# Routed tokens: scattered batch by batch into fixed row ranges of their expert, blocks loaded by address that write the output themselves

## What was changed

Each expert now has a fixed range of CAPR rows in `rows_by_expert`. The place of a token in it is known as soon as its own batch is routed, so each batch is ranked (`r_ranks`, `slots`) and scattered (`scatter(b)`) in its own iteration. A row has 260 columns: the residual rows themselves (not yet normalised), the factor and offset of the layer norm, the gate, and the token's number. A block is loaded from a row address held in a register (`blocks`, `load_block`), normalised by ScalarE, turned and multiplied, with the expert's bias as one more product; VectorE multiplies by the gate and adds the residual, and GpSimd scatters the result to the output by token number. Rows past an expert's tokens come out of zero-filled rows whose number is out of bounds, and are not written. `sorted_y`, the gathers, the gate transposes and bias products of the first six batches, and the final sums are gone. The hidden rows are normalised by ScalarE, not VectorE. The logits come out with tokens on the partitions, without a transpose. All dense units are placed in iteration 9 and behind it. The context's halves use three buffers, not eight; GpSimd and VectorE set up a few more constants.

```diff
     NU = TH * EP
     HR = 8
 
+    CW = D + 4
+    C_RS, C_NB, C_GATE, C_ID = D, D + 1, D + 2, D + 3
+    CAPR = P + NS * P
+    U0 = CAPR // P
+    EARLY = 5
+
     es = ExitStack()
-    scr_h = nc.dram_tensor("sorted_h", [NB * P, D], F32).ap()
-    scr_y = nc.dram_tensor("sorted_y", [NB * P, D], F32).ap()
+    rows_d = nc.dram_tensor("rows_by_expert", [E * CAPR, CW], F32).ap()
+    out_rows = out.rearrange("b t d -> (b t) d")
...
-            sp.wait_ge(s("c_dve"), 3)
-            sp.dma_start(scr_h.rearrange("(p n) d -> p n d", p=P),
-                         zer[:, :].unsqueeze(1).to_broadcast([P, NB, D])).then_inc(s("d_z"), 16)
+            sp.dma_start(ebn[0:1, :, :], expert_b.rearrange("(o e) d -> o e d", o=1)).then_inc(s("d_eb"), 16)
+            sp.dma_start(ebn[32:33, :, :], expert_b.rearrange("(o e) d -> o e d", o=1)).then_inc(s("d_eb"), 16)
+            sp.wait_ge(s("c_dve"), 2)
+            sp.dma_start(rows_d.rearrange("(e r) d -> r e d", e=E)[0:P],
+                         zer[:, :].unsqueeze(1).to_broadcast([P, E, CW])).then_inc(s("d_z"), 16)
             sp.wait_ge(s("g_e"), EP)
...
             def load_block(j):
                 if j >= HR:
-                    sp.wait_ge(s("p_bT"), j - HR + 1)
-                sp.dma_start(hb[:, j % HR, :], scr_h[j * P:(j + 1) * P, :]).then_inc(s(f"d_hb{j % HR}"), 16)
-
-            def store_block(j):
-                sp.wait_ge(s("a_y"), j + 1)
-                sp.dma_start(scr_y[j * P:(j + 1) * P, :], yb[:, j % HR, :]).then_inc(s(f"d_ys{j % HR}"), 16)
+                    sp.wait_ge(s(f"d_o{j % HR}"), 16 * (j // HR))
+                row = sp.value_load(ra[0:1, j:j + 1], min_val=0, max_val=E * CAPR - P)
+                sp.dma_start(hb[:, j % HR, :], rows_d[bass.ds(row, P), :]).then_inc(s(f"d_hb{j % HR}"), 16)
 
             sp.wait_ge(s("g_e"), KC * EP)
+            sp.wait_ge(s("v_be"), 2)
+            sp.wait_ge(s("d_z"), 16)
             sp.wait_ge(s("d_sc"), 16 * NS)
-            for j in range(HR):
+            for j in range(NB):
                 load_block(j)
-            for j in range(NB):
-                if j + HR < NB:
-                    load_block(j + HR)
-                store_block(j)
-            for t in list(range(NS, NT)) + list(range(NS)):
-                if t < NS:
-                    sp.wait_ge(s("v_fin"), t + 1)
-                else:
-                    sp.wait_ge(s("v_dn"), (t // TH - SB) * NU + (EP - 1) * TH + t % TH + 1)
-                sp.dma_start(out[t // TH, (t % TH) * P:(t % TH + 1) * P, :], xr[:, t // TH, t % TH, :]).then_inc(s("d_out"), 16)
-            sp.wait_ge(s("d_out"), 16 * NT)
+            for t in range(NS, NT):
+                sp.wait_ge(s("v_dn"), (t // TH - SB) * NU + (EP - 1) * TH + t % TH + 1)
+                sp.dma_start(out[t // TH, (t % TH) * P:(t % TH + 1) * P, :], xr[:, t, 0:D]).then_inc(s("d_out"), 16)
+            for i in range(HR):
+                sp.wait_ge(s(f"d_o{i}"), 16 * len([j for j in range(NB) if j % HR == i]))
+            sp.wait_ge(s("d_out"), 16 * (NT - NS))
...
             def rsqrt2(b):
                 pool.wait_ge(s("v_ve2"), b + 1)
-                if b >= 1:
-                    pool.wait_ge(s("v_hn"), b)
-                pool.tensor_tensor(rs2[:, :], ve2[:, :], mhalf[:, :], ALU.pow).then_inc(s("g_r2"), 1)
-
-            def scatter():
-                pool.wait_ge(s("v_idx"), 1)
-                pool.wait_ge(s("d_z"), 16)
-                for t in range(NS):
-                    pool.indirect_dma_start(scr_h, bass.IndirectOffsetOnAxis(ap=slot[:, t:t + 1], axis=0),
-                                            hn[:, t, :], None).then_inc(s("d_sc"), 16)
-
-            def gather():
-                for i in range(HR):
-
-                    pool.wait_ge(s(f"d_ys{i}"), 16 * len([j for j in range(NB) if j % HR == i]))
-                for t in range(NS):
-                    pool.indirect_dma_start(gy[:, t, :], None, scr_y,
-                                            bass.IndirectOffsetOnAxis(ap=slot[:, t:t + 1], axis=0)).then_inc(s(f"d_gy{t}"), 16)
+                pool.tensor_tensor(xr[:, tiles(b), C_RS], ve2[:, :], mhalf[:, :], ALU.pow).then_inc(s("g_r2"), 1)
+
+            def scatter(b):
+                if b == 0:
+                    pool.wait_ge(s("d_z"), 16)
+                pool.wait_ge(s("v_slot"), b + 1)
+                for t in range(TH * b, TH * b + TH):
+                    pool.indirect_dma_start(rows_d, bass.IndirectOffsetOnAxis(ap=slot[:, t:t + 1], axis=0),
+                                            xr[:, t, :], None).then_inc(s("d_sc"), 16)
+
+            def store_block(j):
+                pool.wait_ge(s("v_by"), j + 1)
+                pool.indirect_dma_start(out_rows, bass.IndirectOffsetOnAxis(
+                    ap=hb[:, j % HR, C_ID:C_ID + 1].bitcast(U32), axis=0), ob[:, j % HR, :], None,
+                    bounds_check=B * T - 1, oob_is_err=False).then_inc(s(f"d_o{j % HR}"), 16)
+
...
                     split_experts(n)
+                if i == 0:
+                    split_expert_bias()
+                if 0 <= i - 2 < SB:
+                    scatter(i - 2)
+                if i == B:
+                    for j in range(EARLY):
+                        store_block(j)
                 if 0 <= C < B:
                     rsqrt2(C)
-                if i - 2 == SB - 1:
-                    scatter()
-            gather()
...
-        DENSE = {B: [[], [0], [1], [2], [], [3], [4], [5]],
-                 B + 1: [[6], [], [7], [8], [9], [10], [11], [12, 13]]}
-        SUMS = {B: [[], [], [], [], [], [0, 1, 2, 3], [4], [5]],
-                B + 1: [[6], [], [7], [], [], [8, 9, 10], [11], [12, 13]]}
-        STEPS = {B: [[], [], [], [], [], [0, 1], [2, 3, 4], [5, 6, 7, 8]],
-                 B + 1: [[9, 10, 11, 12, 13], [14, 15, 16, 17], [18, 19, 20], [], [], [], [], []]}
-
...
-        LOADS = {B: [[], [0, 1], [2, 3], [4, 5], [6, 7, 8], [9, 10, 11], [12, 13], [14, 15]],
-                 B + 1: [[16, 17, 18], [], [], [], [], [], [], []]}
+            for j in range(EARLY, NB):
+                store_block(j)
+
...
+        STEPS = {B: [[], [0], [1, 2], [3, 4], [5, 6], [7, 8], [9, 10], [11, 12]],
+                 B + 1: [[13, 14], [15, 16], [17], [18], [19], [20], [], []]}
+        DENSE = {B + 1: [[], [], [0], [1], [2], [3], [4], [5]]}
+        SUMS = {B + 1: [[], [], [], [0], [1], [2], [3], [4, 5]]}
+
+
+        LOADS = {B: [[0, 1, 2], [3, 4], [5, 6], [7, 8], [9, 10], [11, 12], [13, 14], [15, 16]],
+                 B + 1: [[17, 18], [], [], [], [], [], [], []]}
...
             def c_hidden_turn(b):
-                pe.wait_ge(s("v_hn"), b + 1)
-                turn4(lambda h, k: hn[:, TH * b + h, k * P:(k + 1) * P]).then_inc(s("p_hT"), 1)
+                pe.wait_ge(s("a_hn"), b + 1)
+                turn4(lambda h, k: hn[:, h, k * P:(k + 1) * P]).then_inc(s("p_hT"), 1)
...
             def c_logits(b):
                 pe.wait_ge(s("v_hL"), b + 1)
+                if b >= 1:
+                    pe.wait_ge(s("v_lc"), b)
+                if b > SB:
+                    pe.wait_ge(s("v_acc"), b - SB)
                 hi, lo = hidden_buf(b)
-                t = three(RT[0:E, 0:T], (lambda k: rH[:, k, :], lambda k: rL[:, k, :]),
-                          (lambda k: hi[:, k, :], lambda k: lo[:, k, :]))
+                for h in range(TH):
+                    t = three(RT_LG[:, h, :], (lambda k: hi[:, k, h * P:(h + 1) * P], lambda k: lo[:, k, h * P:(h + 1) * P]),
+                              (lambda k: rH[:, k, :], lambda k: rL[:, k, :]))
                 t.then_inc(s("p_lg"), 1)
 
-            def r_turn(b):
-                pe.wait_ge(s("a_lg"), b + 1)
-                for h in range(TH):
-                    t = pe.transpose(RT[:, h * E:(h + 1) * E], lgT[:, h * P:(h + 1) * P], identf[0:E, 0:E])
-                t.then_inc(s("p_lt"), 1)
+            def r_ranks(b):
+                pe.wait_ge(s("v_oh"), b + 1)
+                if b >= 1:
+                    pe.wait_ge(s("v_slot"), b)
+                for h in range(TH):
+                    t = TH * b + h
+                    pe.matmul(RT_RK[:, h, :], utri[:, :], oh[:, t, :], start=True, stop=False)
+                    m = pe.matmul(RT_RK[:, h, :], onesb[:, :], cum[:, t, :], start=False, stop=True)
+                if b == SB - 1:
+                    m = pe.matmul(RT_TOT, onesb[:, :], cum[:, NS, :], start=True, stop=True)
+                m.then_inc(s("p_rk"), 1)
 
...
             def r_gates_turn(b):
-                pe.wait_ge(s("v_dsp"), b + 1)
+                pe.wait_ge(s("v_dsp"), b - SB + 1)
+                if b > SB:
+                    pe.wait_ge(s("v_acc"), b - SB)
                 for h in range(TH):
                     t = pe.transpose(RT[0:E, h * P:(h + 1) * P], dsp[:, b % 2, h, :], identf[:, :])
                 t.then_inc(s("p_dT"), 1)
 
             def r_bias(b):
+                pe.wait_ge(s("a_dT"), b - SB + 1)
                 for h in range(TH):
```

(171 more changed lines are left out.)

154 lines of the change are left out of this document (82 added, 72 removed).

## The program it belongs to

```python
x = x + xattn(layernorm(x), ctx)                 # 16 heads, masks, projections with biases
hs = layernorm(x).reshape(-1, 256)               # 2048 tokens
logits = hs @ router_w + router_b                # 8 experts
probs = softmax(logits); idx = argmax(probs)     # one expert per token
gate = probs[idx]
x = x + gate * (hs @ expert_w[idx] + expert_b[idx])
```

## Where the time went without the edit

| | before |
|---|---|
| time, median of 3 | 301.08 us (300.89 to 302.93) |
| the profiled execution: its own time | 296.41 us |
| its span, mean granted clock of TensorE | 294.9 us, 0.943 |
| busy: PE, DVE, ACT, POOL | 234.5, 180.5, 97.5, 103.5 us |
| POOL indirect DMA: scatter x12, gather x12 | 12.0 us, 11.9 us |
| PE busy from 276 to 283 us and from 283 to 290 us | 6.89 us, 0.00 us |

### Its profile

The page is one execution under the profiler, slowest core; times in us unless marked ns, Lnnn a source line. Parts: engine busy times, 40 slices in busy tenths (PEclk is TensorE's granted clock), DMA queues, the critical chain, the costliest instruction groups (busy, mean ns, idle before and its releaser), DMA issues.

```text
span 294.9 us, 5129 instructions
## 1 busy us (share of the span) xinstructions
PE 234.5 (80%) x1787; PEld 166.0 (56%) x1787; DVE 180.5 (61%) x548; ACT 97.5 (33%) x213; POOL 103.5 (35%) x144
## 2 busy tenths in 40 slices
PE   0357769988989979989989988978857579999930
PEld 0346537656666647656655664655525367998720
DVE  3243653466587687777777777765581368645673
ACT  4102013342633524534344344345421013562000
POOL 6571843636407404603703300000037600000671
PEclk9999995899999999999999999999995869999985
DMA  7994000040000000000000000000002243553357
GB/s 228 324 369 162 0 3 1 0 144 0 3 0 2 0 3 0 2 0 2 0 3 0 2 0 3 0 3 0 0 3 106 107 142 92 178 175 110 93 150 241
DMA packets 17672, 19.58 MB, mean 66 GB/s; under 512 B 2408, under 2 KB 16240, under 8 KB 17648
## 3 DMA queue, kind: packets, MB, share of 16 engines
q1 hardware_dynamic: 15776, 14.21, 14.9%
q0 software_dynamic: 1152, 3.15, 3.5%
q10 hardware_dynamic: 720, 1.91, 2.0%
HBM read 10.61 MB, written 8.65 MB: 65 GB/s over the span
## 4 chain that ended last, share of the span: by engine, by line
PE 61%; DVE 16%; issue 7%; DMA 5%; POOL 4%; ACT 3%; another core or an unknown queue 2%; SPq 1%; POOLq 0%; DVEq 0%
PE ps L435 24%; PE ps L515 9%; DVE nm L1034 5%; PE ps L510 5%; PE ps L441 5%; PE ps L483 5%; PE ps L488 4%; POOL hn L341 3%; PE ps L527 3%; DMA kp<-in_key_mask_dram 3%; PE ps L540 3%; DVE qL L964 2%; DMA hn<-sorted_y,slot 1%; PE ps L604 1%
## 5 line engine op out<-in xcount | busy, mean ns | idle before, releaser
L1034 DVE TENSOR_REDUCE nm<-ps 128x4 bf16<-128x480 f32 x64 | 39.0, 652 | 21.3 <-PE ps L488 21.3
L767 ACT ACTIVATE w_nat<-ps 120x512 f32<-120x512 f32 x64 | 34.7, 595 | 45.7 <-PE ps L515 45.7
L327 POOL TENSOR_TENSOR rs<-ve,mhalf 128x2 f32<-128x2 f32 x8 | 5.7, 709 | 92.0 <-DVE ve L913 92.0
L341 POOL DMA_INDIRECT hn<-sorted_y,slot x12 | 11.9, 989 | 29.7 <-DMA sorted_y<-w_nat 26.4
L483 PE MATMUL ps<-idm,tT 128*128 128x480 bf16 x64 | 20.4, 401 | 1.2 <-DVE nm L1034 1.2
L515 PE MATMUL ps<-qH,kbH 32*120 32x256 f32 x128 | 21.4, 330 | 0.0
L527 PE MATMUL ps<-w_nat,va 120*32 120x256 f32 x256 | 20.9, 390 | 0.1
L510 PE MATMUL ps<-tT,sel 128*120 128x512 bf16 x64 | 20.5, 401 | 0.0
L1090 DVE SCALAR_TENSOR_TENSOR xr<-ps,dsp,xr 128x256 f32<-128x256 f32 x32 | 15.5, 484 | 6.5 <-PE ps L435 5.0
L515 PEld LDWEIGHTS ps<-qH,kbH 32*120 32x120 f32 x128 | 11.7, 179 | 13.0 <-issue 13.0
L435 PE MATMUL ps<-cH,wH 128*128 128x120 f32 x32 | 10.8, 336 | 10.2 <-DVE cL L1112 8.3
(11 more groups left out here) (183 smaller groups left out, 659.2 us busy)
## 6 DMA issues: line engine op xcount, KB each, us to landing
sorted_h<-zer SPq DMA_DIRECT2D x1, 2432.0 KB, 13.9
e_nat<-sorted_h SPq DMA_DIRECT2D x19, 128.0 KB, 2.5
sorted_y<-w_nat SPq DMA_DIRECT2D x19, 128.0 KB, 2.0
xr<-in_x_dram SPq DMA_DIRECT2D x8, 256.0 KB, 7.6
e_nat<-in_expert_w_dram SPq DMA_DIRECT2D x2, 1024.0 KB, 7.1
out_dram<-xr SPq DMA_DIRECT2D x16, 128.0 KB
ctxs<-in_ctx_dram ACTq DMA_DIRECT2D x1, 840.0 KB, 7.3
w_nat<-in_Wk_dram ACTq DMA_DIRECT2D x1, 256.0 KB, 3.4
```

What stands on the lines that cost most here:

```text
L341: pool.indirect_dma_start(gy[:, t, :], None, scr_y, bass.IndirectOffsetOnAxis(ap=slot[:, t:t + 1], axis=0)).then_inc(s(f"d_gy{t}"), 16)
L767: act.activation(pr[:, (2 * g + rr) % PR, :, :], ST[rr][0:S, :], ACT.Exp, scale=SCALE).then_inc(s("a_exp"), 1)
L1034: v.tensor_reduce(nm[:, b % 2, h, :, 2 * r:2 * r + 2], MX[rr][:, 0:G * S].rearrange("p (c e s) -> p c e s", c=KC, e=2), AX_X, ALU.max, neg ...
```

## A guess before measuring

It took late scatters that leave TensorE idle from 221 us, and a gather tail without TensorE, to set the end. 301.1 less 11 at the end plus 6 in the middle gave 296 us, range 286 to 305.

## Measured

Slower: a run takes 25.7% more time than it did.

The kernel after the change takes 376.47 us (median of 10 runs, 370.68 to 383.89), the kernel before 300.87 us (median of 10, 295.41 to 302.93). The ratio is 1.257, with a 95% interval of 1.239 to 1.275: slower by a quarter, and far outside the predicted range of 286 to 305 us. Ratios compare only the executions within 1.5% of their kernel's fastest, while a median is taken over all of them, so the two can differ a little. The profiled execution of the kernel after took 383.99 us, one of its longer ones; its span is 382.3 us.

The account below looks back on a forecast made before the run.

Parts of the forecast that it names:

- The wait itself: Middle iterations: two scatter issues on GpSimd before rsqrt2 make the turn of the hidden rows come about 3.5 us later.
- net plus 1.2 us in each of five iterations, 6 us: Middle iterations: the hidden turn's 3.5 us delay less about 2.3 us regained on TensorE, adding 6 us to the time.
- strongest contrary case: Middle iterations: full 3.5 us wait each, nothing regained, TensorE's clock falls behind each wait: 308 us; slower by over 1%, 0.20.
- What was to be regained: Middle iterations: TensorE no longer waits for dsp and omits gate transposes and bias products, about 2.3 us each.
- minus 11 us: End of the kernel: blocks fill TensorE's gaps and the gathers go, so the span ends near 283.5 us, 11 us less.
- the shorter end: Tail: without gathers, TensorE stops near 279 us instead of 283 and the span ends 4.5 us behind it.
- near 226: Block stage: with ten of twelve tiles scattered earlier, blocks can start near 226 us.
- The products for the bias: Block stage: the 19 added products for the bias cost TensorE an estimated 3 us.
- the 7 us of gaps: From 221 us on: early blocks fill 7 of the 7.7 us in which TensorE is idle.

## Looking back

### Why the prediction was wrong

**The main cause.** The kernel spends 212 us of its span with TensorE at half clock, where before it spent 25. The change brings TensorE's idle and thin time together at one place of each iteration, ahead of the turn of the hidden rows. Three parts do it, and undoing them one after the other gave: rsqrt2 issued before the two scatters, 376.5 to 352.4 us; the hidden rows normalised by VectorE instead of ScalarE, to 311.7 us; the logits in their old form, to 303.8 us. The kernel before took 299.8 us. That idle TensorE time at this place brings the half clock is shown by two runs: a delay of two idle GpSimd operations, the only edit to the kernel before, made it 337.7 us although the wait for the hidden rows grew by only 16 us; and two sets of products done twice inside the waits brought the changed kernel with rsqrt2 first from 352.4 to 324.1 us.

**The wait itself was forecast well, in part by luck.** The prediction put the delay of the hidden turn at 3.5 us per iteration, because GpSimd issues two scatters before rsqrt2. The trace shows waits of 3.4 to 4.3 us in six iterations, and with one of 1.31 us ahead of all scatters 24.3 us in all. But with rsqrt2 issued before the scatters 1.31 us of wait stay in these iterations too, which come from ScalarE and not from the scatters.

**The step that failed: "net plus 1.2 us in each of five iterations, 6 us".** It priced idle time at its own length. The hidden turn of batch 6, behind these iterations, comes 70.9 us later than before, not 6. Between 70 us and the end are 188 us of half clock, in which four turning products take 1.09 us instead of 0.63. The prediction had the half clock as its strongest contrary case, but gave it no price of its own: its 308 us are 301.1 less the 11 us won at the end plus five bare waits of 3.5 us (307.6). Here the half clock lasts 10 to 31 us at a time, and between the hidden turns of batches 2 and 3 it holds for 31 of 38 us. In the Trainium skill, "TensorE: Matmul & The Clock Gate", section "HAM oscillation — how this bites in real kernels", a kernel loses clock in every round behind its waits and pays each time. This trace agrees in part: of its eight falls behind 70 us seven come at a hidden turn that waited, three of them before the long wait, and the eighth (325.5 us) among the blocks.

**ScalarE's part was not seen.** The prediction took the move of the normalisation to ScalarE as free. ScalarE needs 0.59 us for a tile where VectorE needed 0.41, and it gets to it only behind the copy of the maxima, which waits for TensorE. With rsqrt2 early the turn still waited 1.31 us, and with the 1.03 us for the slots 2.3 us of 3.2 were idle. This move, and not the scatter order, is worth the larger share: 41 us against 24 in the order in which they were undone, for 8 us of waits against 13. The other order was not run, and the shares may depend on it.

**What was to be regained was regained, but a new wait was left out.** The gate transposes, bias products and the waits for dsp (4.6 us) and for the bias sum (3.4 us) are gone. But TensorE now waits for the slots, 1.03 us in each of five iterations, 5.1 us, for which the prediction had no term, and in three of the six iterations with a long wait the clock fell at the end of this one. Before, bias products stood in TensorE's order ahead of this place; that their absence has a share is argued from the order of the work, and no run puts them back.

**The block stage: minus 11 us did not come.** The early blocks and the shorter end were to give 11 us. Two terms of it held. TensorE's last product to the end takes 3.4 us instead of 12.0. Blocks start early: with the three parts undone the first block is turned at 224.1 us, where before it was at 242.6 and "near 226" was forecast. Two did not. The products for the bias were put at 3 us in all, for which no row was given. Each adds 0.31 us itself, and the product behind it starts 0.31 us before the next where others take 0.12. A block takes 1.44 us of TensorE instead of 0.93, 9.7 us for 19. This is the chain in the kernel with the three parts undone, one block from turn to turn:

```profile
240.19 0.22 PE ps L653 x2
240.41 0.31 PE ps L666
240.72 0.31 PE ps L668
241.03 0.12 PE ps L669
241.16 0.12 PE ps L670
241.27 0.12 PE ps L668
241.39 0.12 PE ps L669
241.51 0.12 PE ps L670
```

And the chain of the kernel before, one block:

```profile
253.64 0.22 PE ps L604 x2
253.86 0.71 PE ps L435 x6
```

The other term is the 7 us of gaps that the early blocks were to fill. From the hidden turn of batch 6 to TensorE's last product that kernel takes 77.8 us (219.25 to 297.0), the kernel before 61.6 (221.3 to 282.9). These are the two stretches, first without the three parts (from, to and length in us; busy us and instructions of PE, PEld, DVE, ACT, POOL; granted clock, DMA share, GB/s):

```profile
219.25:297.00 77.75, 68.89 (x327) 52.07 (x327) 41.55 (x118) 19.50 (x47) 19.51 (x20) 0.85 0.20 57
```

```profile
221.30:282.90 61.60, 53.77 (x308) 44.61 (x308) 33.94 (x98) 16.89 (x47) 18.09 (x20) 0.90 0.39 124
```

TensorE is not busy for 8.9 us of it, before for 7.8: the gaps were not filled. A wait of 5.9 us for the attention output (oL) is gone, but the blocks now wait 5.2 us for rows normalised by ScalarE. It is busy for 15.1 us more. 9.7 of these are the bias products; 24 us of half clock instead of 14 make an estimated 5 more, half of the difference. So the 8.7 us won at the end are more than spent in the blocks, and the early scatter has no net gain left even with the clock nearly restored.

**What stays open.** Why the clock stays down for 10 us at one time and for 31 at another, although TensorE is busy again long before. Why it so often falls at the end of a wait of 0.7 to 1.03 us: in three of six iterations of the changed kernel (120.7, 154.9 and 192.4 us) and in three of six of the kernel before with the delay the fall comes before the long wait. Why filled waits and VectorE's normalisation together (313.2 us) left two stretches of half clock with no wait for the hidden rows before them. How much the 8-column logits have in this: their old form took 8 us off the median in the changed kernel, with the closest runs 1.5 us apart, and their new form in the kernel before gave 302.0 to 313.7 us, too wide to call.

### What to carry to other kernels

Before work is moved in a kernel whose TensorE is near 90% busy in its iterations, look at the idle time that the move leaves in any one place, and do not price it at its length: here waits of 1.03 and 1.31 us stood within 3.2 us, and taking away 8 us of such waits in all saved 41 us. Put an engine's latency-critical small operation (rsqrt2, the normalisation) ahead of its bulk issues, and keep it off an engine whose queue waits for something else. When a change removes filler work of TensorE, check what stood next to it (this last is argued here, and not run).

### What the runs showed that was not expected

- Half clock lasts while TensorE is fully busy. Kernel after:

```profile
160.00:180.00 20.00, 20.00 (x98) 14.44 (x98) 7.66 (x18) 3.98 (x8) 8.56 (x11) 0.50 0.00 1
...
200.00:220.00 20.00, 20.00 (x101) 14.21 (x102) 7.39 (x25) 4.20 (x9) 3.48 (x5) 0.50 0.00 1
```

  The Trainium skill, "TensorE: Matmul & The Clock Gate", section "What's actually happening", says that activity releases the throttle. Here TensorE was busy for 20.00 of 20.00 us at a granted clock of 0.50, so being busy as the profile counts it was not enough; the measurement decides.
- The changed kernel with rsqrt2 first became 28 us faster by doing 96 matmuls more (1920 instead of 1824), whose results were there already.
- One product of 33 rows with 256 columns at the head of six of 128 rows costs 0.50 us of TensorE, not the 0.12 of the others, since the product behind it is slow too. No run tells why.
- Early half clock, between about 27 and 65 us, adds up to 10 to 31 us in different runs, with the same code ahead of it in several of them; no part of the change is shown to have a share in it.
